# Moving the hidden-row transposes behind the gate and up products in the expert pipeline of TensorE

## The edit

The list of stages of TensorE's pipeline in `experts` names the transposes of the hidden rows after the gate and up products, no longer before them. The lags of all stages, the lists of the other engines and every wait stay the same.

```diff
-            pipeline(pe, PAIRS, TILE_RING, [(0, x_columns), (HIDDEN, h_columns), (GATE_UP, gate_up), (DOWN, down)], peel=2)
+            pipeline(pe, PAIRS, TILE_RING, [(0, x_columns), (GATE_UP, gate_up), (HIDDEN, h_columns), (DOWN, down)], peel=2)
```

## The program it belongs to

```python
g = jax.nn.silu(jnp.einsum('bsd,edh->bseh', x, w_gate))
u = jnp.einsum('bsd,edh->bseh', x, w_up)
expert_out = jnp.einsum('bseh,ehd->bsed', g * u, w_down)
routed = jnp.einsum('bse,bsed->bsd', dense_g, expert_out)   # two of eight experts a row
```

## Where the time went without the edit

| | |
|---|---|
| median of three runs | 1553.57 us (1542.47 to 1555.4) |
| the profiled execution's own time, and its span | 1556.52 us, 1554.7 us |
| PE, DVE, ACT busy in the span | 1395.6 us (90%), 995.8 us (64%), 734.1 us (47%) |
| expert stage, 800 to 900 us: PE, DVE, ACT busy | 97.01, 72.54, 54.67 us |
| granted clock there | 1.00 |
| earlier stage, 200 to 250 us: PE busy, granted clock | 41.74 of 50 us, 0.88 |
| start of the experts, 600 to 650 us: PE busy, granted clock | 40.87 of 50 us, 0.81 |

### Profiler output for the unedited kernel

One profiled execution on the slowest core, in us unless ns is written; L12 is line 12 of the kernel. 1 busy time (PEld: TensorE's weight loads), 2 busy tenths in 40 slices (PEclk: granted clock), 3 DMA queues, 4 the chain that ended last, 5 costly groups with the idle time before them and its releaser, 6 DMA issues. The chain is left out here.

```text
span 1554.7 us, 35145 instructions
## 1 busy us (share of the span) xinstructions
PE 1395.6 (90%) x9238; PEld 1233.5 (79%) x9239; DVE 995.8 (64%) x3185; ACT 734.1 (47%) x1848; POOL 511.2 (33%) x554
## 2 busy tenths in 40 slices
PE   4889883899999999439999999996999999999997
PEld 3678772567666667328999999986999999999997
DVE  2545543566666666457777777765777777777776
ACT  2434542676666666215555555552433433433432
POOL 2334330146666666700000000003434434444432
PEclk9769986699999999659999999997999999999999
DMA  9548875455444445312333333323333333333332
GB/s 193 115 96 214 229 206 150 114 161 160 152 147 150 145 142 167 113 56 87 103 102 101 103 102 104 104 86 91 94 100 94 103 99 94 99 104 94 104 100 54
DMA packets 189257, 187.82 MB, mean 121 GB/s; under 512 B 26766, under 2 KB 180284, under 8 KB 189212
## 3 DMA queue, kind: packets, MB, share of 16 engines
q1 hardware_dynamic: 157788, 141.22, 31.7%
q0 software_dynamic: 19328, 37.51, 8.8%
q10 hardware_dynamic: 12096, 8.54, 2.2%
HBM read 105.43 MB, written 81.75 MB: 120 GB/s over the span
## 5 line engine op out<-in xcount | busy, mean ns | idle before, releaser
L1582 ACT ACTIVATE sgs<-ps_g 128x512 f32<-128x512 f32 x135 | 80.6, 597 | 281.9 <-PE ps_u L42 281.9
L1558 POOL DMA_INDIRECT yy<-ys,sluc x180 | 186.7, 1037 | 79.7 <-issue 43.0
L850 POOL DMA_INDIRECT xs<-x2r,slu x180 | 176.5, 980 | 108.2 <-DVE slu L1097 64.2
L1554 POOL COPY sluc<-gidx 128x4 uint32 (+1 forms) x45 | 9.5, 211 | 586.2 <-DVE gidx L1606 395.0
L1687 PE MATMUL ps_d<-late,ph 128*128 128x384 f32 x540 | 156.1, 358 | 1.8 <-DVE oo L1645 1.8
L42 PE MATMUL ps_g<-xah,late 128*128 128x256 f32 x540 | 143.0, 286 | 11.8 <-DVE xbh L1620 11.8
L1627 DVE TENSOR_TENSOR pm<-sgs,ps_u 128x512 f32<-128x512 f32 x135 | 92.9, 688 | 79.2 <-ACT sgs L1582 64.4
L42 PE MATMUL ps_u<-xah,late 128*128 128x256 f32 x540 | 141.8, 284 | 0.0
L1689 PE MATMUL ps_d<-late,pl 128*128 128x192 f32 x540 | 135.2, 250 | 0.0
L42 PEld LDWEIGHTS ps_g<-xah,late 128*128 128x128 f32 x540 | 104.0, 193 | 12.1 <-DVE xbh L1620 12.1
L42 PE MATMUL ps_g<-xbh,late 128*128 128x256 f32 x540 | 109.4, 284 | 0.0
(11 more groups left out here) (299 smaller groups left out, 4093.1 us busy)
## 6 DMA issues: line engine op xcount, KB each, us to landing
xt<-xs SPq DMA_DIRECT2D x186, 96.0 KB
ys<-y SPq DMA_DIRECT2D x186, 96.0 KB
img<-in_x SPq DMA_DIRECT2D x48, 196.0 KB
img<-in_x SPq DMA_DIRECT2D x48, 189.0 KB
h<-hbuf SPq DMA_DIRECT2D x45, 192.0 KB
kqvo<-kqvo SPq DMA_DIRECT2D x45, 192.0 KB
h<-h2s SPq DMA_DIRECT2D x45, 192.0 KB
h2c<-h SPq DMA_DIRECT2D x45, 192.0 KB
```

What stands on the lines that cost most here:

```text
L850: nc.gpsimd.indirect_dma_start(scratch["xs"], bass.IndirectOffsetOnAxis(ap=slu[b][:, j:j + 1], axis=0), x2r[b][:, j // 2, :], None).then_i ...
L1554: nc.gpsimd.tensor_copy(slu[b][:, :], gidx[:, bass.ds(c, 1), :].rearrange("p c k -> p (c k)")).then_inc(s_slu, 1)
L1558: nc.gpsimd.indirect_dma_start(yy[b][:, j, :], None, scratch["ys"], bass.IndirectOffsetOnAxis(ap=slu[b][:, j:j + 1], axis=0)).then_inc(s_y ...
L1582: nc.scalar.activation(sg[m][:, :], ps_g[m][:, :], ACT.Silu).then_inc(s_sg, 1)
```

## Forecast, written ahead of the run

The prediction took TensorE to bound the expert stage, busy 97 of 100 us. Its loop terms summed to 4.7 us against 3.83, 0.87 us a slot or 80 us over 92 slots; it forecast 1636 us, range 1612 to 1680.

## Measured

New time over old: 1.0693, so slower.

The changed kernel takes 1657.61 us (median of 4 runs, 1655.48 to 1662.84) against 1552.91 us for the kernel before in the same comparison. The ratio is 1.0693, with a 95% interval of 1.0638 to 1.0748: the change makes the kernel slower by about 7%. The ratios in this document are formed from the fast runs alone and are not the quotients of the medians given beside them.

A forecast was written before the change was run, and what follows sets the result against it.

The forecast's parts named there:

- the direction: Whole kernel: slower by over 1%, chance 0.94; within 1%, 0.04; faster by over 1%, 0.02.
- the loop: Expert stage, gate and up products through `hidden` to the next products: 4.7 us a slot against 3.83.
- the missing term: Return from `hidden` to the next gate and up products: no separate term, only hand-overs of together about 0.08 us.
- its own sum of 1554 + 80 us: Time before, 1554 us, plus 0.87 us a slot over 92 slots of the expert stage, 80 us.
- The tail that did not come: TensorE's products in the expert stage may stretch at lower granted clocks, making the upper tail longer, to 1680 us.
- The rival to slower: Expert stage: silu and `hidden` not held, TensorE's old slack covers the delay, 1554 us; chance within 1%, 0.04.

## Review

### Why the direction and the loop were right and one term was too small

**The main cause.** The kernel became slower because ScalarE and VectorE work strictly in the order of their lists, and only TensorE's list was changed. On ScalarE `h_lead`, which rounds the transposed hidden rows, stands ahead of the silu; on VectorE `h_rest`, which forms their remainder, stands ahead of `hidden`, the product of silu and up. Once the hidden transposes come behind the gate and up products, these two hold back the silu and `hidden`, and `hidden` frees the only PSUM buffer that the next products write. A slot, one turn of the pipeline, grew from 3.83 to 5.03 us; from the first `hidden` to the last that is 110.4 us. With the lists of ScalarE and VectorE reordered too, and the transposes left behind the products, the kernel took 1553.57 us against 1557.92 for the kernel before (ratio between 0.9921 and 1.0001): the loss came from the two lists that did not follow TensorE's. With VectorE's list alone reordered the slot was 4.51 us, with ScalarE's alone 5.02 us.

In the trace after, the products of one slot end at 856.68, yet the silu starts at 857.69, behind `h_lead`: its input lay ready for 1.01 us. The Trainium skill's page "TensorE: Matmul & The Clock Gate", in the table at its head, calls the queues of ScalarE and VectorE strict first in, first out. The trace agrees: for those 1.01 us the silu did not pass the `h_lead` that was listed ahead of it.

**What the prediction had right.** It named the loop (products, transposes, `h_lead`, `h_rest`, `hidden`, and again) and said that TensorE would change from the bound to one that waits. It gave 2.03 us for the products, 0.43 for the transposes, 0.64 for `h_lead`, 0.86 for `h_rest` and 0.56 for `hidden`. In the slot after they are 2.03 (854.65 to 856.68), 0.43 (to 857.11), 0.64 (857.15 to 857.79), 0.85 (857.83 to 858.68) and 0.56. The silu did run beside `h_rest`, as it said (857.69 to 858.17 against 857.83 to 858.68). TensorE's idle time in a slot was expected to be over a microsecond and is 1.05 to 1.29 us in the slots shown.

Over 92 slots the missing term is 0.34 x 92 = 31 us; with it the forecast of 1636 us would have been about 10 us above the measured 1657.61 us instead of 22 us below it. Of these 10 us, 2 are what the forecast stood above its own sum of 1554 + 80 us, and 4.1 are what the rest of the profiled span was shorter; what is left is within the spread of single runs, 1655.48 to 1662.84 us.

The Trainium skill's page "Perfetto Trace Analysis" says, under "Sequencer-only Instruction", that an instruction which the sequencer does alone waits for its semaphore there, before the next one is decoded, while by "Tensor Engine Instruction" a matrix product waits in a queue and lets the sequencer go on. The two hand-overs, 0.24 to 0.48 us with the wait ahead of register work and 0.05 us with the wait on the product, agree with that.

**The tail that did not come.** The prediction held its upper range open because stretches of the kernel before with TensorE busy for some 83% had granted clocks of 0.81 to 0.88. Here TensorE is busy for 77% of the stretch from 800 to 900 us at a granted clock of 1.00, and only the stretch from 690 to 800 us shows less, 0.98. The products of the slot shown took the same 2.03 us as before. Next to nothing of the loss is clock. That the time lay well above the forecast and still inside the range is in part luck: the room above was left for a lower clock, and the return from `hidden` took it.

**The rival to slower.** It held that the silu and `hidden` would not be held by the consumers of the transposes and that the time would stay at 1554 us. In the trace after both are held, the silu for 1.01 us by `h_lead`; a time near 1554 us came only with all three lists reordered.

### What to carry to other kernels

In a software pipeline over several in-order engines, moving a stage in one engine's list is only half a change: go through the lists of the engines that consume it, and see which later work there now stands behind the late input. Add up the loop from a buffer's use to its next use, engine by engine in list order, before trusting the busy shares; an engine at 97% can turn into one that waits. And when a loop closes through a wait, count what the waiting engine's sequencer still has to do behind it, or put that work ahead of the wait.

### What was not expected of the hardware

The return from `hidden` to the next products, with one or two register operations and an address instruction behind the wait, cost 0.24 us in one slot of three and 0.43 to 0.48 us in the other two, although TensorE shows no busy time then; with this work ahead of the wait it was 0.05 us. And TensorE kept a granted clock of 1.00 from 800 to 1150 us with a gap of 1.05 to 1.29 us in the slots shown, while stretches of the kernel before with a higher busy share, 82% and 83%, had 0.81 and 0.88; why those had less stays open.
